# A three-layer graph network: edge attributes loaded feature-major, and both first normalisations of a pair on one engine

## The diff under test

The host hands over a second copy of the edge attributes, `attr_tiles`, in tiles of 512 edges with features first, so each tile is loaded straight into `attT` (one buffer of four). PE's four transposes of attributes per step and ACT's copy of them go, and the product with `Wa` becomes the first of the three of the gate. In the first normalisation the first group of a pair is done as the second was: ACT applies scale and offset, DVE multiplies by gamma and adds `xin`; its eight DVE instructions of 128x128 go. Both groups' `sel` of the next pair are built between the links, into four buffers instead of two; before, one was built there and one after `first_sum` of the pair's first group. The blocks of messages that the sums read are loaded once for each span of a pair instead of once for each piece of a group.

```diff
 TAIL_CUTS = [0, 43, 86, P]
 TAIL_SPANS = TAIL // SUPER * PER_SUPER
 SPANS = TAIL_SPANS + (GROUPS - TAIL) * (len(TAIL_CUTS) - 1)
+SUPERS = -(-GROUPS // SUPER)
+PAIR_SPANS = [range(0, PER_SUPER // 2 + 1), range(PER_SUPER // 2 + 1, PER_SUPER)]
+PAIR_COLS = 8
...
+def attribute_tiles(attr):
+
+    tiles = np.stack([attr[tile_base(q):tile_base(q) + TILE].reshape(P, J, D).transpose(2, 1, 0) for q in range(TILES)])
+    return np.ascontiguousarray(tiles.reshape(TILES * D, TILE))
+
+
...
-        first_edge = sb("first_edge", [1, BLOCKS * P], I32)
+        first_edge = sb("first_edge", [1, SUPERS, 2, PAIR_COLS], I32)
...
-        eatt = [sb(f"eatt{u}", [P, J, D]) for u in range(UNITS)]
+        eatt = [sb("eatt0", [P, J, D])]
...
-        sel = [sb(f"sel{s}", [P, J, P]) for s in range(2)]
+        sel = [sb(f"sel{s}", [P, J, P]) for s in range(SLOTS)]
...
-        attT = sb("attT", [P, J, P])
+        attT = [sb(f"attT{u}", [P, J, P]) for u in range(UNITS)]
...
                     waits.append(("stats", upto(*member(last, 1))))
                 if old := unit_at(r, u, 2):
                     waits.append(("stats2", upto(*member(old, 1))))
-                scales = Scales(mine if chain else None, no, C, 2 * PAIR, waits, off=J)
-                if pair:
-                    build(member(pair, 1), C, scales.go)
-                moments = mine["stats"][:].rearrange("p n g t (e s) -> p (n g t e) s", s=3)
-                if last:
-
-                    a, b = member(last, 0), member(last, 1)
-                    sa, sb_ = a[1] % SLOTS, b[1] % SLOTS
-                    for j in range(J):
+                scales = Scales(mine if chain else None, no, C, 2 * PAIR, waits)
+                if pair and after:
+                    for i in range(2):
+                        build(member(after, i), C, scales.go)
                         scales.go()
-                        ins = v.scalar_tensor_tensor(norm1[:, sa, j, :], y[:, sa, j, :], moments[:, j:j + 1, 1], gamma[:, 0, :], ALU.subtract, ALU.mult)
-                    ins.then_inc(C["w"], 1)
                 scales.end()
                 if last:
                     if gone:
                         dve.wait_ge(C["out"], upto(*member(gone, 1)))
-                    dve.wait_ge(C["chain"], no * LINKS)
-                    dve.wait_ge(C["w"], unit_upto(*last))
-                    for j in range(J):
-                        ins = v.scalar_tensor_tensor(y2[:, sa, j, :], norm1[:, sa, j, :], mine["rstd"][:, j:j + 1], xin[a[1]][:, j, :], ALU.mult, ALU.add)
-                    ins.then_inc(C["y2"], 1)
-                    dve.wait_ge(C["normed"], unit_upto(*last))
-                    v.tensor_tensor(norm1[:, sb_], norm1[:, sb_], gamma[:].to_broadcast([P, J, D]), ALU.mult).then_inc(C["wb"], 1)
-                    dve.wait_ge(C["y2"], upto(*a))
-                    row_stats(y2[:, sa], other["stats"][:, 1, 0], C["stats2"])
-                    dve.wait_ge(C["wb"], unit_upto(*last))
-                    v.tensor_tensor(y2[:, sb_], norm1[:, sb_], xin[b[1]][:], ALU.add).then_inc(C["y2"], 1)
-                    dve.wait_ge(C["y2"], upto(*b))
-                    row_stats(y2[:, sb_], other["stats"][:, 1, 1], C["stats2"])
+                    for i in range(2):
+                        g = member(last, i)
+                        s = g[1] % SLOTS
+                        dve.wait_ge(C["normed"], upto(*g))
+                        v.tensor_tensor(norm1[:, s], norm1[:, s], gamma[:].to_broadcast([P, J, D]), ALU.mult).then_inc(C["wb"], 1)
+                        dve.wait_ge(C["wb"], upto(*g))
+                        v.tensor_tensor(y2[:, s], norm1[:, s], xin[g[1]][:], ALU.add).then_inc(C["y2"], 1)
+                        dve.wait_ge(C["y2"], upto(*g))
+                        row_stats(y2[:, s], other["stats"][:, 1, i], C["stats2"])
                 if tile and not C["any"]:
                     dve.wait_ge(C["half"], unit_upto(*tile))
                     v.scalar_tensor_tensor(msgT[:], gate[:], 1.0, half_msg[:], ALU.add, ALU.mult).then_inc(C["msgT"], 1)
                     stage_tile(unit_at(r, u, -STAGED), C)
                 if pair:
                     first_sum(member(pair, 0), other["stats"][:, 0, 0])
-                    if after:
-                        build(member(after, 0), C)
...
-                        s = g[1] % SLOTS
-                        pe.wait_ge(C["blocks"][s], blocks_upto(*g))
+                        if i == 0:
+                            pe.wait_ge(C["blocks"][pair[1]], blocks_upto(*pair))
                         pe.wait_ge(C["built"], upto(*g))
-                        for k, (_, r0, r1, _) in enumerate(pieces_of(*g)):
-                            ins = te.matmul(acc[:, :, r0:r1], xsrc[:, SLOTS * s + k, :], sel[i][:, :, r0:r1], start=False, stop=(r1 == P))
+                        for n, r0, r1, _ in pieces_of(*g):
+                            ins = te.matmul(acc[:, :, r0:r1], xsrc[:, ring(g[1], n), :], sel[g[1] % SLOTS][:, :, r0:r1], start=False, stop=(r1 == P))
...
-                    pe.wait_ge(C["att"][s], (tile[0] + 1) * 16)
-                    for rows, b in ((esrc, 0), (eatt, 2), (edst, 1)):
+                    for rows, b in ((esrc, 0), (edst, 1)):
...
                 if tile:
-                    pe.wait_ge(C["edges"], unit_number(*tile) * 3 + 1)
-                    te.matmul(by_j(banks[3]), weights["Ws"][:], srcT[:], start=True, stop=False)
-                    pe.wait_ge(C["edges"], unit_number(*tile) * 3 + 2)
-                    te.matmul(by_j(banks[3]), weights["Wa"][:], attT[:], start=False, stop=False)
-                    pe.wait_ge(C["edges"], unit_number(*tile) * 3 + 3)
+                    pe.wait_ge(C["att"][tile[1]], (tile[0] + 1) * 16)
+                    te.matmul(by_j(banks[3]), weights["Wa"][:], attT[tile[1]][:], start=True, stop=False)
+                    pe.wait_ge(C["edges"], unit_number(*tile) * 2 + 1)
+                    te.matmul(by_j(banks[3]), weights["Ws"][:], srcT[:], start=False, stop=False)
+                    pe.wait_ge(C["edges"], unit_number(*tile) * 2 + 2)
                     te.matmul(by_j(banks[3]), weights["Wd"][:], dstT[:], start=False, stop=True).then_inc(C["logits"], 1)
                     te.matmul(by_j(banks[0]), weights["Wm"][:], srcT[:], start=True, stop=True).then_inc(C["gatemm"], 1)
...
                     if last := unit_at(r, u, 1):
-                        s = member(last, 1)[1] % SLOTS
                         act.wait_ge(C["chain"], unit_number(r, u) * LINKS)
-                        for j in range(J):
-                            c = J + j
-                            ins = a.activation(norm1[:, s, j, :], y[:, s, j, :], ACT.Identity, bias=LN[u % 2]["off"][:, c:c + 1], scale=LN[u % 2]["rstd"][:, c:c + 1])
-                        ins.then_inc(C["normed"], 1)
+                        for i in range(2):
+                            s = member(last, i)[1] % SLOTS
+                            for j in range(J):
+                                c = i * J + j
+                                ins = a.activation(norm1[:, s, j, :], y[:, s, j, :], ACT.Identity, bias=LN[u % 2]["off"][:, c:c + 1], scale=LN[u % 2]["rstd"][:, c:c + 1])
+                            ins.then_inc(C["normed"], 1)
 
                 if tile:
-                    for n, (into, b) in enumerate(((srcT, 0), (attT, 2), (dstT, 1))):
-                        act.wait_ge(C["edgeT"], unit_number(*tile) * 3 + n + 1)
+                    for n, (into, b) in enumerate(((srcT, 0), (dstT, 1))):
+                        act.wait_ge(C["edgeT"], unit_number(*tile) * 2 + n + 1)
                         a.copy(into[:], by_j(banks[b])).then_inc(C["edges"], 1)
...
-                ready_tile, ahead = unit_at(r, u, 1 - AHEAD), unit_at(r, u, -STAGED)
+                ready_tile, ahead = unit_at(r, u, 1 - AHEAD), unit_at(r, u, 1 - STAGED)
...
-                if ahead and regular:
-                    q, s = unit_number(*ahead), ahead[1]
-                    if not isinstance(r, int) or q >= UNITS:
-                        sp.wait_ge(C["edgeT"], (unit_upto(*ahead) - UNITS) * 3)
-                    base = tile_base(q) if isinstance(r, int) else q * TILE
-                    sp.dma_start(eatt[s][:], attr[bass.ds(base, TILE), :].rearrange("(p j) f -> p j f", j=J)).then_inc(C["att"][s], 16)
                 if after and regular:
-                    groups = [member(after, i) for i in range(2)]
-                    edges = [[sp.value_load(first_edge[0:1, bass.ds(span_base(*g) + n, 1)], min_val=0, max_val=E - P)
-                              for n, _, _, _ in pieces_of(*g)] for g in groups]
-
+                    spans = PAIR_SPANS[after[1] % 2]
+                    _, edges = nc.values_load_multi_w_load_instructions(first_edge[:].rearrange("p c i s -> p (c i s)")[0:1, bass.ds(unit_number(*after) * PAIR_COLS, len(spans))],
+                                                 engines=[mybir.EngineType.SP], min_val=0, max_val=E - P)
                     if ready_tile:
```

(41 more changed lines are left out.)

## The program it belongs to

```python
# L0: twice
agg = segment_sum(x[src], dst);  h = relu(relu((x + agg) @ W1 + b1) @ W2 + b2)
x = layernorm(x + h)
# L1
gate_logits = e[src] @ Ws + bs + (e[dst] @ Wd + bd) + (a @ Wa + ba)
msg = sigmoid(gate_logits) * (e[src] @ Wm + bm)
agg = segment_sum(msg, dst)
h = silu(concatenate([e, agg]) @ W1 + b1)
upd = h @ W2 + b2
x = e + upd
x = (x - mean(x)) * rsqrt(var(x) + 1e-5) * gamma + beta     # the "first" normalisation
# and around it
x = layernorm(e + x)                                        # the second
```

## Where the time went without the edit

| what | value |
|---|---|
| time, median of 3 | 1444.87 us |
| the profiled execution, its own time | 1441.8 us |
| its span in the trace | 1439.8 us |
| PE busy | 1291.6 us (90%) |
| DVE busy | 1145.6 us (80%) |
| ACT busy | 883.4 us (61%) |
| layer C, 1100 to 1200 us: PE, DVE, ACT busy | 99.65, 93.13, 80.46 us |
| start of the W1g matmuls in steps two apart (layer C) | 1104.66, 1130.02 us |

### One profiled run, no edit

One profiled execution on the slowest core, in us unless ns is written; L12 is line 12 of the kernel. 1 busy time (PEld: TensorE's weight loads), 2 busy tenths in 40 slices (PEclk: granted clock), 3 DMA queues, 4 the chain that ended last, 5 costly groups with the idle time before them and its releaser, 6 DMA issues.

```text
span 1439.8 us, 32721 instructions
## 1 busy us (share of the span) xinstructions
PE 1291.6 (90%) x7761; PEld 1013.3 (70%) x7761; DVE 1145.6 (80%) x4246; ACT 883.4 (61%) x1864; POOL 923.7 (64%) x958
## 2 busy tenths in 40 slices
PE   1599999999879999999993999999999999999983
PEld 0487777777767877777772677777777777777762
DVE  5365656666549999999993499999999999999987
ACT  0133333333327777777784577788777778877765
POOL 5577777777577777777767776666666666666200
PEclk9999999999989999999996999999999999999996
DMA  5466666666468888888865666666666666666531
GB/s 79 121 219 205 201 204 203 206 205 205 153 223 246 275 269 280 274 267 272 271 209 155 194 202 207 211 193 201 200 202 204 210 204 189 205 199 209 159 127 61
DMA packets 208617, 292.21 MB, mean 203 GB/s; under 512 B 47242, under 2 KB 93136, under 8 KB 208566
## 3 DMA queue, kind: packets, MB, share of 16 engines
q1 hardware_dynamic: 165558, 229.09, 47.3%
q0 software_dynamic: 30400, 62.37, 18.0%
q10 hardware_dynamic: 12608, 0.20, 0.6%
HBM read 201.92 MB, written 89.60 MB: 202 GB/s over the span
## 4 chain that ended last, share of the span: by engine, by line
PE 52%; DVE 17%; DMA 11%; issue 10%; POOL 5%; ACT 3%; DVEq 1%; SPq 0%; POOLq 0%; ACTq 0%
PE bank L831 8%; DMA xsrc<-in_x,index 5%; PE bank L894 5%; PE bank L839 5%; DMA xsrc<-h,index 5%; PE bank L850 5%; POOL xsrc L1081 4%; PE bank L883 4%; DVE stats L547 4%; PE bank L928 4%; PE bank L869 4%; PE bank L834 3%; PE bank L907 3%; PE bank L914 2%; PE bank L919 2%
## 5 line engine op out<-in xcount | busy, mean ns | idle before, releaser
L1081 POOL DMA_INDIRECT xsrc<-h,index x270 | 265.9, 985 | 95.1 <-issue 65.5
L967 ACT ACTIVATE outt<-ysum,off,rstd 128x128 f32<-128x128 f32 x784 | 322.6, 488 | 5.8 <-DVE off L582 5.8
L1081 POOL DMA_INDIRECT xsrc<-in_x,index x270 | 257.1, 952 | 94.1 <-issue 66.8
L540 DVE TENSOR_SCALAR sel<-consts,dst_local 128x188 f32<-128x188 f32 (+6 forms) x1026 | 284.4, 316 | 1.0 <-issue 0.3
L1081 POOL DMA_INDIRECT esrc<-x,tile_index x196 | 187.7, 958 | 151.7 <-DVE tile_index L531 98.7
L831 PE MATMUL bank<-sel,xsrc 128*128 128x188 f32 (+6 forms) x1368 | 228.6, 307 | 58.5 <-DMA xsrc<-in_x,index 34.1
L831 PEld LDWEIGHTS bank<-sel,xsrc 128*128 128x128 f32 x1368 | 206.5, 193 | 68.7 <-issue 52.1
L1081 POOL DMA_INDIRECT edst<-x,tile_index x196 | 194.5, 993 | 63.9 <-issue 58.8
L547 DVE BATCH_NORM_STATS2 stats<-ysum 128x6 f32<-128x256 f32 x588 | 223.0, 421 | 5.1
L982 ACT ACTIVATE hid<-bank,col_b1a 128x512 f32<-128x512 f32 x98 | 67.3, 687 | 230.3 <-PE bank L839 230.3
L649 DVE COPY hT<-bank 128x512 f32<-128x512 f32 x98 | 67.8, 692 | 138.5 <-PE bank L834 138.5
(11 more groups left out here) (136 smaller groups left out, 2506.3 us busy)
## 6 DMA issues: line engine op xcount, KB each, us to landing
xin<-in_x SPq DMA_DIRECT2D x98, 256.0 KB, 3.5
xin<-h SPq DMA_DIRECT2D x98, 256.0 KB, 3.3
xres<-in_x SPq DMA_DIRECT2D x98, 256.0 KB
xin<-x SPq DMA_DIRECT2D x98, 256.0 KB, 4.1
h<-outt SPq DMA_DIRECT2D x97, 256.0 KB
x<-outt SPq DMA_DIRECT2D x97, 256.0 KB
out_dram<-outt SPq DMA_DIRECT2D x97, 256.0 KB
xsrc<-msgs SPq DMA_DIRECT2D x342, 64.0 KB
```

The source lines that it names most:

```text
L540: last = v.tensor_scalar(sel[u % 2][:, :, r0:r1], local_node[:, :, q0:q0 + r1 - r0], goes_to, None, ALU.is_equal)
L967: last = a.activation(outt[u % L["outs"]][:, j, :], value[:, j, :], ACT.Identity, bias=ln["off"][:, c:c + 1], scale=ln["rstd"][:, c:c + 1])
L1081: g.indirect_dma_start(dest, None, rows, bass.IndirectOffsetOnAxis(ap=index, axis=0)).then_inc(done, 16)
```

## A guess before measuring

Layer C was taken to be bound by a ring of waits through VectorE, TensorE and ScalarE, close to TensorE's own work. Net 1.35 us a step over 49 steps gave 1445 + 66 = 1511 us; 1509 was taken, range 1472 to 1530.

## Timing with the edit

New time over old: 1.0495, so slower.

The changed kernel takes 1516.22 us (median of 4, 1514.95 to 1519.63) against 1445.15 us before: 1.0495 times as long, 95% interval 1.0481 to 1.051, 71.1 us more. The whole difference arises in layer C. In both traces the stretch from 480 to 810 us (layer B) is alike: TensorE is busy for 292.28 us of it before and 291.27 us after.

A forecast was written before the change was run, and what follows sets the result against it.

The forecast's parts named there:

- 1445 + 66 = 1511 us: Layer C: 1.35 us more in each of 49 steps, 66 us, added to the time of the kernel before.
- TensorE is packed, at 99.65 of 100 us, but the ring is as long: Layer C: TensorE's work and a ring through both engines lie close; four transposes go, 0.44 us, to about 12.2 us a step.
- The eight small instructions that leave VectorE give back next to nothing: Layer C: four filled gaps between links, four ran while ScalarE normalised, 1.88 us from last link to gamma in either kernel.
- the forecast had 1.5: From gamma to `msgT` on VectorE: 2.68 us becomes 4.2 us, so `msgT` comes 1.5 us later.
- Among the links seven builds replace four builds and four products: VectorE among the links: 0.2 us less a step, an estimate.
- the build ahead of the second sum was free: VectorE before the second group's sum: moving the building out frees nothing, since that sum waits for W2.
- Net 1.35 us, a step of 14.0 us.: Layer C: a step of 14.0 us in place of 12.65; over 49 steps 66 us.
- TensorE's idling "might cost it some granted clock": Layer C: TensorE idles near 13% of a step, which might lower its granted clock; no size given.
- W2 waits behind W1g, and so for `msgT`.: TensorE, layer C: `msgT` releases the W1g matmuls, which stand ahead of the second group's W2; no separate size given.

## Afterwards

### Why the prediction was right, and where it fell short

A time of 1509 us was forecast, 1472 to 1530; 1516.22 us was measured. The sum behind it gave 1445 + 66 = 1511 us; for the 2 us that the forecast lies lower no term was given.

Main cause: the first group's first normalisation, done by ScalarE with gamma and addition on VectorE, lengthens a closed ring of waits that sets the step of layer C. The ring runs: the finished messages `msgT` (VectorE), their product W1g and the second dense layer W2 of the second group (TensorE), that group's sum and statistics, 13 links (VectorE), normalisation (ScalarE), gamma, addition and statistics (VectorE), the next `msgT`. With only this part put back the changed kernel took 1455.38 us in place of 1516.22; with only this part made, the kernel before went from about 1444 to 1496.92 us.

- *TensorE is packed, at 99.65 of 100 us, but the ring is as long, so less work on TensorE buys nothing.* Right. The step stayed 12.65 us long. With the attributes loaded features first and nothing else changed the kernel took 1442.65 us, ratio 0.9992 (0.9982 to 1.0003), and the 0.44 us a step saved on TensorE turned into waiting for `msgT`.
- *The eight small instructions that leave VectorE give back next to nothing, since four ran while ScalarE normalised.* Right for those four: between the last link and gamma lie 1.89 us after (1205.17 to 1207.06) and 1.88 us before, and VectorE now waits in them. The other four did cost a little: with the normalisation alone moved a step grew by 1.06 us, where the part from the product with gamma to `msgT` alone had grown by 4.25 - 2.68 = 1.57 us (the forecast had 1.5). The rest, about 0.5 us, came back among the links.
- *Among the links seven builds replace four builds and four products, and the build ahead of the second sum was free.* Right in sum; before, it was three builds in one step and four in the next. From the second group's sum to the last link passed 5.06 us before and pass 4.79 us now, 0.27 us less where 0.2 was estimated. VectorE now waits 0.89 us for W2 where it built matrices before, and all seven builds stand on the ring. Put among the links with the products kept, they came with 0.29 us a step (1455.38 against 1442.65 us for the whole kernel; the new block loads came in too, and TensorE waited for them 0.4 us in all).
- *Net 1.35 us, a step of 14.0 us.* Of 33 steps between 860 and 1340 us, 27 take 13.95 to 14.09 us, 14.00 us on average. The parts measured apart agree, the step before, the normalisation and the matrices: 12.65 + 1.06 + 0.29 = 14.00 us.
- *TensorE's idling "might cost it some granted clock".* This is the term that was under-sized: nothing was added for it. TensorE was idle for 11% of the time, near the 13% forecast. The other six of the 33 steps took 14.46 to 15.58 us; each of them holds 2 us at a mean granted clock of 0.50 to 0.55, and together they took 5.0 us more than six steps of 14.00 us. That is what 1516 lies above the sum of 1511. No run holds the clock up and leaves all else, so this is read from the trace and not isolated; kernels with less waiting (steps of 12.95, 13.64 and 13.71 us) show a clock of 1.00 between 1000 and 1300 us, the changed one 0.97.
- *W2 waits behind W1g, and so for `msgT`.* True of this kernel, but only one of two branches. Moving `msgT` alone ahead of the second group's gamma, addition and statistics made the kernel slower, 1530.27 us, because the first group's sum, which empties the PSUM bank of W2, stayed behind them: W2 waited 1.72 us for it. With that sum moved as well the same instructions took 1489.8 us. In the changed kernel this branch ended 0.38 us before W2 started behind W1g, so no wait showed it.

The Trainium skill, page "Perfetto Trace Analysis", section "Identifying the Most-Contended Engine", would have the engine of highest occupancy improved first, and judges TensorE by its share of peak arithmetic and by how busy its weight loads are, not by how busy its matmuls are. By the busy shares VectorE (93.13%, against 74.45% for weight loads) was the one to relieve. The change took 0.9 us of work a step off it, and the time grew by 5%, because that work did not leave the ring in sum; here the measurement decides against the rule. The Trainium skill's advice in the same page, section "Optimization Strategy", to find the gaps and then the semaphore and the instruction that ends each, agrees with what was found: the 0.47 us for which VectorE waited for ScalarE was its one named gap in a step before the change, which lengthened this wait to 1.71 us (and brought a second, of 0.89 us for W2).

### What to carry to other kernels

When two or three engines are all above 90%, look for the closed path through them before moving work: start at one instruction, follow what releases it back to the same instruction of the step before, and add up. Work moved off a full engine shortens the step only if it leaves that path, and an instruction that fills a wait costs next to nothing where it stands; take it away and the wait remains. Before reordering, list all that the next engine waits for, the emptying of its output buffer too: a second branch that ends a little earlier than the first (0.38 us here) hides in the profile and takes over as soon as the first is moved.

### What the runs showed of the hardware

TensorE waited about 1.8 us once in every step of the changed kernel, but the granted clock fell in some steps only, six of 33. Where it fell, it was 0.64 over 4.8 us, and W1g took 1.86 in place of 1.00 us, as matmuls at the lower of the two levels (1.2 and 2.4 GHz) would. With TensorE waiting 15.8/15 = 1.05 us a step for `msgT` (the normalisation moved alone) the clock was 1.00 from 1100 to 1300 us; with 22.5/14 = 1.6 us (the whole change) it was 0.97 in the same stretch.

The Trainium skill, "TensorE: Matmul & The Clock Gate", Part 1, says that the clock is either full or half and follows how busy the array has been; the near doubling of W1g right behind a wait agrees. Why the same wait brought the clock down in some steps and not in others, no run shows.
